# Edge pass of a graph layer rebuilt: equal sources found by TensorE on source bits, scatters in pairs, no GpSimd additions

### What does this kernel compute?

```python
h = relu(layernorm(x))                       # x: 50000 nodes x 160 (64 scalars, 32 vectors of 3)
xs, xv = split(h[dst]); es, ev = split(e)    # e: 50000 edges x 32 (8 scalars, 8 vectors of 3)
out_s = (einsum('ea,eb,abc->ec', xs, es, W1) * c1 + einsum('eai,ebi,abc->ec', xv, ev, W2) * c2) / sqrt(2)
out_v = (einsum('ea,ebi,abc->eci', xs, ev, W3) * c3 + einsum('eai,eb,abc->eci', xv, es, W4) * c4) / sqrt(2)
messages = concat(out_s, out_v) @ Wm + bm    # 50000 x 160
agg = segment_sum(messages, src, 50000)      # src is random, dst is sorted
return x + h + concat(h, agg) @ Wu + bu
```

### Which lines change?

The three W2 product pairs are no longer added by GpSimd: TensorE contracts each by itself, and all contractions write 32-column pieces in PSUM. The node's vectors are repeated four times by ScalarE before the transposes, so that the transposes write all 128 partitions, where before partitions were filled by DMAs and narrow copies. The W3 products read a half of the rows each. The source number is stored as 16 signed bits under the edge attributes; a matmul of the bits of two tiles gives 16 where sources are equal, a second adds -32768 on one side of the diagonal within a tile, and ScalarE turns it into 0 or 1 with a bias of -15 and a Relu, which also counts. Sums by source go over pairs of tiles, rows of a repeated source but one go to rows behind the output, and two scatters are in flight at a time. The order of TensorE's and ScalarE's work in a block is new. ("..." stands for lines left out; copies and semaphores that only follow are among them.)

```diff
-        def pair_of(u):
-            n = 2 * (u % 2)
+        BANK_A, BANK_B = 6, 7
+        def pair_of(q, u):
+            n = 2 * ((q + u) % 2)
             return ps[:, n:n + 2, :]
...
+            pool.affine_select(out=late[:, :], in_=late[:, :], compare_op=ALU.is_ge, fill=LATE, base=0,
+                               pattern=[[1, P]], channel_multiplier=-1).then_inc(s_const, 1)
...
-            def add_products(k, q, i3, h):
-                wait(s_prod, k * STEPS + EV[i3] + 1)
-                if i3 == 2:
-                    wait(s_vsum, k * ADDS_PER_BLOCK + h + 1)
-                to = prod[:, q, FIRST[EV0] + h, :]
-                pool.tensor_tensor(to, to, prod[:, q, FIRST[EV[i3]] + h, :], ALU.add).then_inc(s_vsum, 1)
+            def scatter_pair(k, q, n):
+                if n == 0:
+                    wait(s_rows, k + 1)
+                wait(s_dd, k * 2 + n + 1)
+                if after(k, 1) or n > 0:
+                    wait(s_scat, k * (G * 16) + n * 32)
+                scatter(k, q, 2 * n)
+                scatter(k, q, 2 * n + 1)
...
+            def sign_bits(b):
+                if after(b.g, 2):
+                    act.wait_ge(s_et_ps, b.g - 1)
+                nc.scalar.activation(ep_s[:, b.par, :, KR:KE].rearrange("p g n -> p n g"),
+                                     bits_u[:, :, bass.ds(b.g, 1), :].rearrange("p n b g -> p n (b g)"),
+                                     ACT.Copy, bias=-1.0, scale=2.0).then_inc(s_bits, 1)
...
-            def copy_aux(k, q, n, turn):
...
+            def repeat_vectors(k, q, c, i3):
+                if i3 == 0:
+                    act.wait_ge(s_gath[q], (c + 1) * (G * 16))
+                at = S0 + V0 * i3
+                nc.scalar.activation(hr[:, i3, :, :].rearrange("p g (r a) -> p g r a", r=4),
+                                     hg[:, q, :, at:at + V0][:, :, None, :].to_broadcast([P, G, 4, V0]),
+                                     ACT.Copy).then_inc(s_hr, 1)
+            def copy_scalars(k, q, c):
+                act.wait_ge(s_xx_ps, k + 1)
+                if after(k, 1):
+                    act.wait_ge(s_xs[1 - q], (c + 1) * (8 * 16))
+                for n in range(2):
+                    last = nc.scalar.activation(xx[S0 * n:S0 * (n + 1), :], ps[0:S0, BANK_A, :], ACT.Copy)
+                last.then_inc(s_xx, 1)
...
+                if i3 == 0 and after(k, 2):
+                    act.wait_ge(s_prod, (k - 1) * GROUPS)
+                nc.scalar.activation(operand[:, q, XV + i3, :], bank, ACT.Copy).then_inc(s_xv, 1)
+            def copy_w3(k, q):
+                for n, bank in enumerate((BANK_A, BANK_B)):
+                    act.wait_ge(s_y3_ps, k * 2 + n + 1)
+                    nc.scalar.activation(operand[:, q, Y3 + n, :], ps[:, bank, :], ACT.Copy).then_inc(s_y3, 1)
...
+            def match(k, q, n):
+                act.wait_ge(s_same_ps, k * 2 + n + 1)
+                if n == 0 and after(k, 2):
+                    act.wait_ge(s_rowf, k - 1)
+                bank = ps[:, (BANK_A, BANK_B)[n], :]
+                for t, cols in ((0, slice(0, P)), (1, slice(P, 3 * P))):
+                    last = nc.scalar.activation(same[:, n, cols], bank[:, cols], ACT.Relu, bias=less_15[:, 0:1],
+                                                scale=1.0, accum_out=count[:, q, 2 * n + t:2 * n + t + 1])
+                last.then_inc(s_same, 1)
             def edge_block(k, q, c, nxt=True, nxt3=True):
                 o = 1 - q
...
+                if nxt:
+                    for i3 in range(3):
+                        repeat_vectors(k + 1, o, c + q, i3)
+                    copy_scalars(k + 1, o, c)
+                    copy_vectors(k + 1, o, 0, ps[:, BANK_B, :])
+                if after(k, 1):
                     copy_tp(k - 1)
                 if nxt:
...
+                    copy_w3(k + 1, o)
+                    copy_vectors(k + 1, o, 1, pair_of(q, ES0)[:, 1, :])
+                if after(k, 1):
+                    copy_messages(k - 1, 0)
+                    copy_messages(k - 1, 1)
+                    copy_sums(k - 1, o, 0)
+                    copy_sums(k - 1, o, 1)
+                if nxt:
+                    copy_vectors(k + 1, o, 2, pair_of(q, ES1)[:, 1, :])
+                slot_src(k, q)
                 if nxt3:
...
                     slot_dst(k + 3, o)
+                match(k, q, 0)
+                match(k, q, 1)
             slot_dst(0, 0)
             slot_dst(1, 1)
...
+            for i3 in range(3):
+                repeat_vectors(0, 0, 0, i3)
+            copy_scalars(0, 0, None)
             slot_dst(2, 0)
...
+                last = v.tensor_scalar(bits_u[:, n].rearrange("p b g -> p (b g)"), src_u[:, :], n, 1,
+                                       ALU.logical_shift_right, ALU.bitwise_and)
+            last.then_inc(s_tables, 1)
...
-            def owners(k, q):
...
+            def find_rows(k, q):
+                dve.wait_ge(s_same, k * 2 + 2)
                 dve.wait_ge(s_mslot, k + 1)
...
-            def row_numbers(k, q):
...
+            def bound_rows(k, q):
+                dve.wait_ge(s_rowf, k + 1)
                 if after(k, 2):
                     dve.wait_ge(s_scat, (k - 1) * (G * 16))
...
+                v.tensor_tensor(row_slot[:, q, :], row_f[:, :], dump_row[:, :], ALU.min).then_inc(s_rows, 1)
...
-            def aux(k, q, c, n):
...
+            def scalars(k, q, c):
+                pe.wait_ge(s_gath[q], (c + 1) * (G * 16))
+                for t in range(G):
+                    r = nc.tensor.transpose(ps[:, BANK_A, P * t:P * (t + 1)], hg[:, q, t, 0:P], ident[:, :])
+                r.then_inc(s_xx_ps, 1)
+            def vectors(k, q, i3, bank):
+                pe.wait_ge(s_hr, k * 3 + i3 + 1)
+                for t in range(G):
+                    r = nc.tensor.transpose(bank[:, P * t:P * (t + 1)], hr[:, i3, t, :], ident[:, :])
+                r.then_inc(s_xv_ps, 1)
+            def w3_products(k):
+                for n, bank in enumerate((BANK_A, BANK_B)):
+                    half = slice(S0 * n, S0 * (n + 1))
+                    mm(ps[:, bank, :], w3r[half, :], xx[half, :], start=True, stop=True).then_inc(s_y3_ps, 1)
+            def replicate(k, q, u):
+                banks = pair_of(q, u)
+                for j, r in enumerate(REPS[u]):
+                    last = mm(banks[:, j, :], rep[:, r, :], et[0:KR, q, :], start=True, stop=True)
+                last.then_inc(s_rep, 1)
+            sums_a = [ps[0:V0, 4, :], ps[V0:S0, 4, :]]
+            sums_b = [ps[S0:S0 + V0, 5, :], ps[S0 + V0:P, 5, :]]
+            tp_v = [ps[S0:S0 + V0, 4, :], ps[S0 + V0:P, 4, :], ps[0:V0, 5, :]]
+            def to_scalars(sums, w, p, start=False, stop=False):
+                for n in range(2):
+                    mm(sums[n], w[:, V0 * n:V0 * (n + 1)], p, start=start, stop=stop)
+            def to_vectors(i3, w, p, start=False, stop=False):
+                return mm(tp_v[i3], w, p, start=start, stop=stop)
+            def contract(k, q, u):
+                pr = prod[:, q]
+                f = FIRST[u]
+                if u == EV0:
+                    to_scalars(sums_a, w2c[:, 0, :], pr[:, f, :], start=True)
+                    to_scalars(sums_b, w2c[:, 1, :], pr[:, f + 1, :], start=True)
+                elif u == EV1:
+                    for h in range(2):
+                        to_scalars(sums_a, w2c[:, h, :], pr[:, f + h, :])
+                        to_vectors(0, sum_b[:, :], pr[:, FIRST[EV0] + 2 + h, :], start=(h == 0))
+                        to_vectors(1, sum_b[:, :], pr[:, f + 2 + h, :], start=(h == 0))
+                elif u == EV2:
+                    for h in range(2):
+                        to_scalars(sums_b, w2c[:, h, :], pr[:, f + h, :])
+                        to_vectors(2, sum_b[:, :], pr[:, f + 2 + h, :])
                 else:
...
+                    end = u == ES1
+                    to_scalars(sums_a, w1c[:, n, 0, :], pr[:, f, :], stop=end)
+                    to_vectors(0, w4c[:, n, :], pr[:, f + 2, :], stop=end)
+                    to_vectors(1, w4c[:, n, :], pr[:, f + 3, :], stop=end)
+                    to_scalars(sums_b, w1c[:, n, 1, :], pr[:, f + 1, :], stop=end)
+                    last = to_vectors(2, w4c[:, n, :], pr[:, f + 4, :], start=(u == ES0), stop=end)
+                    if end:
                         last.then_inc(s_contr, 1)
...
-            def contract_added(k, q):
...
+            def sums_by_source(k, n):
+                o = [ps[:, (BANK_A, BANK_B)[n], D * t:D * (t + 1)] for t in range(2)]
+                mm(o[0], same[:, n, 0:P], m_s[:, 2 * n, :], start=True, stop=False)
+                mm(o[0], same[:, n, P:2 * P], m_s[:, 2 * n + 1, :], start=False, stop=True)
+                mm(o[1], same[:, n, 2 * P:3 * P], m_s[:, 2 * n + 1, :], start=True, stop=True).then_inc(s_dd_ps, 1)
+            def source_matches(k, q, n):
+                bank = ps[:, (BANK_A, BANK_B)[n], :]
```

(259 more changed lines are left out.)

222 lines of the change are left out of this document (66 added, 156 removed).

### What did one profiled run look like?

One profiled execution on the slowest core, in us unless ns is written; L12 is line 12 of the kernel. 1 busy time (PEld: TensorE's weight loads), 2 busy tenths in 40 slices (PEclk: granted clock), 3 DMA queues, 4 the chain that ended last, 5 costly groups with the idle time before them and its releaser, 6 DMA issues.

```text
span 2293.8 us, 41457 instructions
## 1 busy us (share of the span) xinstructions
PE 1945.8 (85%) x10694; PEld 1015.7 (44%) x10694; DVE 1790.3 (78%) x3373; ACT 1183.8 (52%) x2455; POOL 1711.0 (75%) x1784
## 2 busy tenths in 40 slices
PE   6999997888888888888888888888888888888884
PEld 5888886333333333333333333333333333333331
DVE  8999995887777777777877777777777777778772
ACT  5777775455445444544545445454545444545441
POOL 4555554688888788888788788888888888888774
PEclk9999998899999999999999999999999999999997
DMA  5999995344444444444444444444444444444441
GB/s 184 369 329 317 314 318 202 79 82 83 81 80 85 81 81 81 85 83 80 81 80 86 80 81 87 80 84 81 84 81 87 80 83 82 83 81 84 81 75 17
DMA packets 187288, 267.91 MB, mean 117 GB/s; under 512 B 39046, under 2 KB 124562, under 8 KB 187260
## 3 DMA queue, kind: packets, MB, share of 16 engines
q1 hardware_dynamic: 111770, 203.22, 29.0%
q0 software_dynamic: 75264, 64.28, 20.6%
q10 hardware_dynamic: 226, 0.10, 0.0%
HBM read 82.80 MB, written 107.58 MB: 83 GB/s over the span
## 4 chain that ended last, share of the span: by engine, by line
issue 28%; PE 20%; POOL 19%; DMA 13%; ACT 12%; DVE 6%; POOLq 1%; ACTq 0%; DVEq 0%; SPq 0%
DMA out_rows<-dd_s,row_slot 12%; POOL prod L473 11%; POOL hg L452 6%; PE ps L916 3%; PE ps L918 3%; PE ps L926 3%; PE ps L831 3%; ACT prod L530 3%; ACT htb L539 2%; PE ps L833 2%; ACT et_w L543 2%; DVE prod L768 2%; PE ps L885 2%; ACT operand L583 1%; POOL out_rows L462 1%
## 5 line engine op out<-in xcount | busy, mean ns | idle before, releaser
L462 POOL DMA_INDIRECT out_rows<-dd_s,row_slot x392 | 624.4, 1593 | 260.4 <-DMA out_rows<-dd_s,row_slot 154.8
L473 POOL TENSOR_TENSOR prod<-prod 128x512 f32<-128x512 f32 x392 | 551.6, 1554 | 10.9 <-DVE prod L776 7.5
L768 DVE TENSOR_TENSOR prod<-operand,ps 128x2560 f32<-128x2560 f32 x196 | 551.8, 2815 | 10.0
L452 POOL DMA_INDIRECT hg<-h_dram,dst_slot x392 | 388.4, 991 | 132.3 <-issue 118.3
L609 ACT ACTIVATE tp<-ps 128x512 f32<-128x512 f32 x196 | 106.4, 595 | 659.0 <-PE ps L918 659.0
L787 DVE SCALAR_TENSOR_TENSOR same<-ps,srcf_slot,upto 128x128 f32<-128x128 f32 x392 | 114.1, 347 | 393.8 <-PE ps L939 393.7
L772 DVE TENSOR_TENSOR prod<-operand,ps 128x1024 f32<-128x1024 f32 x294 | 355.6, 1210 | 19.2 <-PE ps L895 19.2
L776 DVE TENSOR_TENSOR prod<-operand,ps 128x1024 f32<-128x1024 f32 x294 | 355.6, 1210 | 0.0
L926 PE MATMUL ps<-prod,w2c 128*64 128x512 f32 x392 | 140.1, 802 | 248.9 <-POOL prod L473 248.9
L895 PE MATMUL ps<-et,rep 112*128 112x512 bf16 x882 | 292.3, 386 | 10.7 <-DVE prod L768 5.3
L592 ACT ACTIVATE operand<-ht_raw 32x512 f32<-32x512 f32 x392 | 245.7, 627 | 5.8
(11 more groups left out here) (112 smaller groups left out, 2792.0 us busy)
## 6 DMA issues: line engine op xcount, KB each, us to landing
operand<-ht_raw SPq DMA_DIRECT2D x1176, 64.0 KB
h_dram<-prod SPq DMA_DIRECT2D x49, 640.0 KB, 5.4
out_rows<-prod SPq DMA_DIRECT2D x49, 640.0 KB, 3.5
prod<-in_x SPq DMA_DIRECT2D x27, 640.0 KB, 6.4
prod<-in_x SPq DMA_DIRECT2D x22, 560.0 KB, 5.2
et_dram<-et_w SPq DMA_DIRECT2D x49, 224.0 KB, 5.8
et<-et_dram SPq DMA_DIRECT2D x98, 112.0 KB
hg<-h_dram,dst_slot POOLq DMA_INDIRECT x392
```

What stands on the lines that cost most here:

```text
L452: pool.indirect_dma_start(out=hg[:, q, t, :], out_offset=None, in_=h_dram, in_offset=bass.IndirectOffsetOnAxis(ap=dst_slot[:, q, t:t + 1], ...
L462: pool.indirect_dma_start(out=out, out_offset=bass.IndirectOffsetOnAxis(ap=row_slot[:, q, t:t + 1], axis=0), in_=dd_s[:, q, t, :], in_offs ...
L473: pool.tensor_tensor(to, to, prod[:, q, FIRST[EV[i3]] + h, :], ALU.add).then_inc(s_vsum, 1)
L768: last = v.tensor_tensor(prod[:, q, f:f + 5, :], op[:, XS:XS + 5, :], banks[:, 0:1, :].to_broadcast([P, 5, W]), ALU.mult)
```

### How long did it take before?

| | before |
|---|---|
| time, median of 3 | 2291.69 us (2291.6 to 2291.78) |
| profiled execution, span | 2293.8 us |
| PE busy | 1945.8 us (85%) |
| DVE busy | 1790.3 us (78%) |
| ACT busy | 1183.8 us (52%) |
| POOL busy | 1711.0 us (75%) |

### What was predicted before the run?

TensorE was to set the edge pass's pace: 15.2 us at full clock plus 3.2 of net added work, 18.4 us a block against 18.8, saving 20 to 60 us. Predicted 2,240 us, range 2,160 to 2,335, chance of faster 0.68.

### Faster or slower?

New time over old: 1.0186, so slower.

The changed kernel takes 2335.49 us (median, 2334.67 to 2335.91), the kernel before 2291.74 us on the same chip: a ratio of 1.0186, with a 95% interval of 1.0172 to 1.0201. It is slower by 1.9%. The profiled execution spans 2332.9 us. By the medians the change costs 43.8 us, by the two profiled executions 39.1 us, since that of the kernel before was a long one; its gain in the edge pass may be some 4 us smaller than the table says.

The account below looks back on a forecast made before the run.

Parts of the forecast that it names:

- the sixteen bit tables: Ahead of the node pass: building the tables of source bits adds about 4 us.
- The failed step: Node pass: nothing added except about 4 us for sixteen bit tables ahead of it.
- The mechanism in the edge pass: Edge pass: GpSimd's adds and their wait go, TensorE sets the pace; 0.2 to 0.6 us a block gained, 20 to 60 in all.
- the wait for GpSimd's additions: Edge pass, before the w2 matmuls: 69.7 us of TensorE waiting, with part of the clock lost; it would go.
- the forecast's 20 to 60 us: Edge pass: total gain, from 0.2 to 0.6 us a block against 18.8 us before.
- TensorE's sum for a block after: Edge pass: 15.2 us at full clock plus 3.2 of net added work, 18.4 us, with perhaps 0.2 for handshakes.
- handshakes: Edge pass: perhaps 0.2 us a block lost between engines, where no clock is lost.
- the ten small bf16 matmuls: Edge pass, TensorE's source matches: they add 0.9 us a block.
- The side-by-side pieces: Edge pass, W3 products: half the rows each, run side by side, save one of two 1.02 us pieces, put at −0.9 us.
- The two ways to a slower kernel: Edge pass: W3 halves not overlapping (+0.9), TensorE waiting 0.4 us more on ScalarE's copies; 19.6 us, 2,370 us; slower overall: 0.27.
- The contraction rounds: Edge pass, TensorE: nine rounds in place of seven at about 0.96 us each, adding 1.9 us a block.

### Why was the prediction wrong?

The main cause of the measured outcome is not in the edge pass, which the change rebuilt. It is one wait at the head of ScalarE's order in the node pass. The prediction, 2,240 us and faster, said of the node pass only that the sixteen bit tables add about 4 us ahead of it. It had no term for the new ScalarE instruction that turns the bits into ±1 in each node block.

**The failed step: the node pass was taken as unchanged.** The forecast put the node pass's cost at 4 us; it was 62.3 us (382.0 to 444.3 us). The new instruction takes 0.49 us, and ScalarE had that time to spare. But it stood first in the block's order and waited for TensorE's transposes of two blocks before, about 1.5 us. Behind it stood the deviation and the Relu, for which VectorE and TensorE wait. This made a loop of 4.29 us where a block took 3.66 before: 62 us over 98 blocks, against a gain of 23 us in the edge pass. With the same instruction moved to the end of the block's order, the node pass ended 59.3 us earlier and the kernel took 2275.57 us, 0.8% less than the kernel before. That run settles place against work, as the work was the same. The sixteen tables took 3.5 us of VectorE, near the 4 forecast, but older tables went with the change, so that with the bits last the first node block's statistics began only 1.2 us later than before. In that run the node pass ended 3.0 us later than before; what made the rest of these 3.0 us was not tested.

**The mechanism in the edge pass was right.** The prediction said that the wait for GpSimd's additions and the low clock behind it would go, that TensorE would set the pace, and that 20 to 60 us would be gained. The wait is gone (it was 69.7 us in 500, 2.7 a block), the clock went from 0.95 to 1.00, TensorE is busy without a gap, and 23 us were gained. That TensorE's work is the limit was shown by taking some away: without the four matmuls a block that mark one side of the diagonal the kernel with its bits written last took 92 us less (2183.49 us, one run).

**That the gain fell into the forecast's 20 to 60 us is partly luck.** The edge pass before was put at 1,840 us, as if the node pass ended at about 450 us; it ended at 382.0 us, and the edge pass was 1,912 us. So a block before was put at 18.8 us where the mean was 19.1, and TensorE's sum for a block after was put at 18.6 us (18.4 and 0.2 for handshakes) where it is 18.90. Both were about 0.3 low, and the difference stood. The largest miss in the sum is the ten small bf16 matmuls, put at 0.9 us and measured at 1.38, because 128-row and 16-row ones alternate. With the bits written last and the same ten in groups, these took 0.97 us, and the kernel 2237.16 us.

**The side-by-side pieces overlapped as forecast, but saved less.** The two half-height W3 matmuls run over each other: 1.06 us for both, where two full-height matmuls took 0.86 each. That saves 0.66 us a block and not the 0.9 put down, the second miss in the sum. The two ways to a slower kernel that the prediction named, W3 halves one after the other and TensorE waiting for ScalarE's copies, did not happen. The contraction rounds took 8.43 us for nine, 0.94 each, against the 0.96 assumed.

**Why so little came of so much.** One part alone, TensorE contracting the six W2 tiles and GpSimd adding nothing, brought the kernel before to 2180.72 us. That is 95 us below the changed kernel even with its bits written last. The other parts (repeated vectors transposed in full, source matches on bits, sums over pairs) give TensorE more work: it is busy 18.90 us a block with them and 16.9 without. They relieve VectorE and GpSimd, which in that run were busy only 79% and 58% of the stretch. There TensorE was 95% busy and a block took 17.8 us, with 0.9 us lost to gathers that came behind serial scatters. It is one run, but its distance of 95 us is far beyond the few us by which runs of a kernel differ here. Whether scatters in pairs would win this back without the rest was not tried.

### What carries over to other kernels?

A new instruction is priced by where its wait stands in its engine's order, not only by its duration: half a microsecond on an engine with time to spare cost 0.63 us a block here, because everything behind its wait came late. Put such work behind what the busiest engine waits for. And read the diff in every stage that it touches, above all the one that it is not about. Once one wait is removed, ask again which engine sets the pace before work is moved onto it from engines that have room.

### What did the runs show of the hardware?

- Changes between a matmul that fills 128 rows and one that fills 16 cost time. In the changed kernel the next matmul starts about 0.16 us later across such a change and 0.06 us later between two of 16 rows (bf16, 128 columns). Four changes a block fewer saved 0.41 us of TensorE time (the ten took 0.97 us in place of 1.38). "Mode switching requires drain", says the Trainium skill (TensorEngine Tiling (Array Packing), Key Properties): changing the tiling mode drains the engine. By that sentence the order of small matmuls matters, and the two orders measured here agree.
- Splitting contractions into pieces of 32 columns brought nothing over pieces of 64: nine rounds took 8.43 us in the changed kernel, 0.94 each. In the kernel before without the additions, the three W2 rounds in 64-column pieces took 2.62 us (12 instructions, from 1207.95 to 1210.57 us of its timeline), 0.87 each.
- ScalarE does its work strictly in order, so that one wait at the head delayed instructions whose inputs were there. The Trainium skill (Perfetto Trace Analysis, Tensor Engine Instruction (MATMUL, LD_WEIGHTS)) calls ACT (ScalarE), DVE and GpSimd "strict FIFO"; the 4.29 us loop and its end when one instruction was moved agree.
